# Attention with a joined query-key table and split-product scores, and another order of jobs in the state-space stage

### Which function is being tuned?

```python
x = x + mamba(layernorm(x))        # in_proj, conv, silu, x_proj, softplus, scan with 16 states, gate, out_proj
x = x + ffn(layernorm(x))          # 8 experts, top 2, capacity 80 of a sequence; hidden 1024, relu
x = x + attention(layernorm(x))
x = x + ffn(layernorm(x))

def attention(x):
    q, k, v = x @ w_q, x @ w_k, x @ w_v
    scores = where(causal, (q @ k.T) / sqrt(256), -inf)
    return softmax(scores) @ v
```

### What was edited?

In attention, w_q and w_k are multiplied with each other once, ahead of the first sequence; the scores are then the product of the normed input times this joined table (`G`, two jobs) with the normed input, and both products are split in high and low parts with three products each. The mask is added to the diagonal block alone. The norms are the other form that the state-space stage already uses: `bn_aggr` on VectorE, two small GpSimd operations, and the apply on ScalarE. The jobs of a sequence are spread over five turns in place of three, and A_RING has two empty places. The weight parts are no longer made in the first experts stage. In the state-space stage the same jobs stand beside other steps and in another order in the rings. Below, the removed engine orders of attention are left out (they stand in the kernel above), as are most of the moved steps of the state-space stage and TensorE's order, which is that of A_RING.

The diff:

```diff
-RING_JOBS = ("G3", "Z0", "U2", "T0", "O0", "T1", "U3", "I0", "O1", "I1", "G0", "Z1", "I2", "I3", "S", "RT0", "RT1",
-             "DA0", "DA1", "DA2", "DA3", "G1", "RL", "U0", "Z2", "U1", "G2", "Z3", "RP", "-")
-MM_JOBS = ("G3", "Z0", "U2", "T0", "O0", "T1", "U3", "I0", "I1", "O1", "G0", "Z1", "I2", "I3", "S", "RT0", "RT1",
-           "DA0", "DA1", "DA2", "DA3", "G1", "RL", "U0", "Z2", "U1", "G2", "Z3", "RP")
-ACT_JOBS = ("U2", "T0", "T1", "U3", "S", "RT0", "RT1", "DA0", "DA1", "DA2", "DA3", "U0", "U1")
-DVE_JOBS = ("G3", "Z0", "O0", "I0", "O1", "G0", "I1", "Z1", "I2", "I3", "G1", "RL", "Z2", "G2", "RP", "Z3")
+RING_JOBS = ("G3", "Z0", "U2", "O0", "T0", "T1", "U3", "I0", "I1", "O1", "G0", "Z1", "I2", "I3", "S", "RT0", "RT1",
+             "DA0", "DA1", "DA2", "DA3", "G1", "RL", "U0", "Z2", "U1", "G2", "RP", "Z3", "-")
+MM_JOBS = ("G3", "Z0", "U2", "O0", "T0", "T1", "U3", "I0", "I1", "O1", "G0", "Z1", "I2", "I3", "RT0", "RT1", "S",
+           "DA0", "DA1", "DA2", "DA3", "G1", "RL", "U0", "Z2", "U1", "G2", "RP", "Z3")
+ACT_JOBS = ("U2", "T0", "T1", "U3", "RT0", "S", "RT1", "DA0", "DA1", "DA2", "DA3", "U0", "U1")
+DVE_JOBS = ("G3", "Z0", "O0", "I0", "I1", "O1", "G0", "Z1", "I2", "I3", "G1", "RL", "Z2", "G2", "RP", "Z3")
...
-                        if s == 17 and has_first(turn + 1):
+                        if s == 16 and has_late(turn):
+                            prompt_rstd(pool, r.norm, turn - 2)
+                        if s == 22 and has_first(turn + 1):
                             prompt_rstd(pool, norm, turn + 1)
-                        if s == 17 and has_late(turn):
-                            prompt_rstd(pool, r.norm, turn - 2)
                         if s == 26 and has_first(turn):
                             softplus(pool, turn, par, 0)
-                        if s == 28 and has_first(turn):
+                        if s == 30 and has_first(turn):
                             softplus(pool, turn, par, 1)
-                        if s == 29 and has_first(turn):
                             softplus(pool, turn, par, 2)
-                        if s == 30 and has_first(turn):
+                        if s == 31 and has_first(turn):
                             softplus(pool, turn, par, 3)
                         if 1 <= s < 1 + NT * K and has_late(turn - 1):
...
+                            summed_copy(act, turn, row, 1)
                         if s == 19 and first:
                             delta_b(act, turn)
                         if s == 19 and late:
-                            route_turned(act, turn, 0)
                             route_turned(act, turn, 1)
-                        if s == 20 and first:
...
                             out_proj(pe, turn, 0)
                             out_proj(pe, turn, 1)
                         if s == 2 and first:
+                            turn_x(pe, turn, 0)
+                        if s == 3 and first:
...
 
 
-A_RING = (("P1", 1), ("P2", 1), ("P3", 1), ("O0", 1), ("O1", 1), ("O2", 1), ("O3", 1), ("T0", 0), ("T1", 0),
-          ("Q0", 0), ("Q1", 0), ("K0", 0), ("K1", 0), ("RT0", 1), ("RT1", 1), ("S0", 0), ("S1", 0), ("RL", 1),
-          ("S2", 0), ("S3", 0), ("RP", 1), ("P0", 0), ("V0", 0), ("V1", 0))
-A_ACT = (("V1", 1), ("P1", 1), ("P2", 1), ("P3", 1), ("Q0", 0), ("Q1", 0), ("K0", 0), ("K1", 0), ("RT0", 1),
-         ("RT1", 1), ("S0", 0), ("S1", 0), ("S2", 0), ("V0", 0), ("S3", 0), ("P0", 0))
-A_DVE = (("O0", 1), ("O1", 1), ("O2", 1), ("O3", 1), ("T0", 0), ("T1", 0), ("RL", 1), ("RP", 1))
-A_LAST, A_STEADY = 2, 4
+A_RING = (("T0", 1), ("P1", 2), ("O0", 2), ("RT1", 3), ("T1", 1), ("P2", 2), ("O1", 2), ("P3", 2), ("O2", 2),
+          ("O3", 2), ("RL", 3), ("G0", 1), ("G1", 1), ("V0", 1), (None, 0), ("V1", 1), ("RP", 3), (None, 0),
+          ("S0", 1), ("S1", 1), ("S2", 1), ("RT0", 2), ("P0", 1), ("S3", 1))
...
-        wq_hi, wk_hi, wv_hi, wq_lo, wk_lo, wv_lo = k.att_w
+        wq, wk, wv = k.att_raw
+        wqT, wkT = (sb(n, [P, NC, C]) for n in ("wqT", "wkT"))
+        wqk_hi, wqk_lo, wv_hi, wv_lo = (sb(n, [P, NC, C], F32R) for n in ("wqk_hi", "wqk_lo", "wv_hi", "wv_lo"))
...
+        r = Router(sb, sem, k, k.slots2, None, bank_of("RL"), bank_of("RP"), copies=2, norm=PromptNorm)
+        norm = PromptNorm(sb, sem, k, "norm")
...
-
-        def take_norm(dve, row, par):
-            wait_product(dve, row - 1, "T1")
-            norm_apply(dve, norm, x2[:, par], xn, row)
...
+        def joined_low(dve, row, par, m):
+            dve.wait_ge(g_hi.sem, g_hi.at(row, m + 1))
+            dve.tensor_tensor(gT_lo[:, par, m, :], bank_of(f"G{m}"), gT_hi[:, par, m, :].bitcast(F32),
                               ALU.subtract).then_inc(dve_took.sem, 1)
...
+        def weights_turned(pe):
+
+            pe.wait_ge(k.att_ld, 48)
+            for bank, tile in ((q_bank, wq), (k_bank, wk)):
+                for m in range(NC):
+                    for c in range(NC):
+                        mm = pe.transpose(bank[:, m * C + c * P:m * C + (c + 1) * P], tile[:, c, m * P:(m + 1) * P], k.ident[:])
+                mm.then_inc(w_turned, 1)
+
+        def weights_joined(pe):
+
+            pe.wait_ge(w_copied, 2)
+            for c in range(NC):
+                for m in range(NC):
+                    mm = pe.matmul(qk_bank[:, c * C:(c + 1) * C], wqT[:, m, c * P:(c + 1) * P], wkT[:, m, :],
+                                   start=(m == 0), stop=(m == NC - 1))
+            mm.then_inc(w_joined, 1)
+
+        def weights_copied(act):
+            act.wait_ge(k.att_ld, 48)
+            act.activation(wv_hi[:], wv, ACT.Copy).then_inc(w_hi, 1)
+            for n, (dst, bank) in enumerate(((wqT, q_bank), (wkT, k_bank))):
+                act.wait_ge(w_turned, n + 1)
+                act.activation(dst[:].rearrange("p m c -> p (m c)"), bank, ACT.Copy).then_inc(w_copied, 1)
+            act.wait_ge(w_joined, 1)
+            act.activation(wqk_hi[:].rearrange("p k c -> p (k c)"), qk_bank, ACT.Copy).then_inc(w_hi, 1)
+
+        def weights_low(dve):
+            dve.wait_ge(w_hi, 2)
+            dve.tensor_tensor(wqk_lo[:].rearrange("p k c -> p (k c)"), qk_bank,
+                              wqk_hi[:].rearrange("p k c -> p (k c)").bitcast(F32), ALU.subtract).then_inc(w_lo, 1)
+            dve.tensor_tensor(wv_lo[:], wv, wv_hi[:].bitcast(F32), ALU.subtract).then_inc(w_lo, 1)
+
+        def take_norm(act, row, par):
+            wait_product(act, row - 1, "T1")
+            prompt_apply(act, norm, x2[:, par], xn, row)
+
+        def route_apply(act, row, par):
+            act.wait_ge(r.sent.sem, r.sent.at(row - 2, 16 * NT * K))
+            prompt_apply(act, r.norm, x3[:, par], r.xn[:, par, :, 0:C], row)
...
-        def project(pe, row, par, which, m):
-            bank = job_bank(pe, row, f"{which}{m}")
+        def join(pe, row, par, m):
+            bank = job_bank(pe, row, f"G{m}")
             wait_taken(pe, row, "T1")
-            high, low = {"Q": (wq_hi, wq_lo), "K": (wk_hi, wk_lo)}[which]
+            if m == 0 and isinstance(row, int) and row == 0:
+                pe.wait_ge(w_lo, 2)
             for c in range(NC):
                 ws = slice(m * P, (m + 1) * P)
-                pe.matmul(bank, high[:, c, ws], xnT_hi[:, par, c, :], start=(c == 0), stop=False)
-                pe.matmul(bank, high[:, c, ws], xnT_lo[:, par, c, :], start=False, stop=False)
-                mm = pe.matmul(bank, low[:, c, ws], xnT_hi[:, par, c, :], start=False, stop=(c == NC - 1))
+                pe.matmul(bank, wqk_hi[:, c, ws], xnT_hi[:, par, c, :], start=(c == 0), stop=False)
+                pe.matmul(bank, wqk_hi[:, c, ws], xnT_lo[:, par, c, :], start=False, stop=False)
+                mm = pe.matmul(bank, wqk_lo[:, c, ws], xnT_hi[:, par, c, :], start=False, stop=(c == NC - 1))
...
         def scores(pe, row, par, i):
-            bank, ks = job_bank(pe, row, f"S{i}"), slice(0, (i + 1) * P)
-            wait_taken(pe, row, "K1")
-            pe.matmul(bank[:, ks], k.identb[:], k.future[:, T - (i + 1) * P:], start=True, stop=False)
+
+            bank, ks, ts = job_bank(pe, row, f"S{i}"), slice(0, max(i + 1, 2) * P), slice(i * P, (i + 1) * P)
+            wait_taken(pe, row, "G1")
+            pe.matmul(bank[:, ts], k.identb[:], k.future[:, T - P:], start=True, stop=False, skip_group_check=True)
             for c in range(NC):
-                mm = pe.matmul(bank[:, ks], qT[:, par, c, i * P:(i + 1) * P], kT[:, par, c, ks], start=False, stop=(c == NC - 1))
+                pe.matmul(bank[:, ks], gT_hi[:, par, c, ts], xnT_hi[:, par, c, ks], start=False, stop=False, skip_group_check=True)
+                pe.matmul(bank[:, ks], gT_hi[:, par, c, ts], xnT_lo[:, par, c, ks], start=False, stop=False, skip_group_check=True)
+                mm = pe.matmul(bank[:, ks], gT_lo[:, par, c, ts], xnT_hi[:, par, c, ks], start=False, stop=(c == NC - 1),
+                               skip_group_check=True)
...
             @block.gpsimd
             def _(pool):
```

(127 more changed lines are left out.)

269 lines of the change are left out of this document (95 added, 174 removed).

### Where does the old version spend its time?

One profiled execution on the slowest core, in us unless ns is written; L12 is line 12 of the kernel. 1 busy time (PEld: TensorE's weight loads), 2 busy tenths in 40 slices (PEclk: granted clock), 3 DMA queues, 4 the chain that ended last, 5 costly groups with the idle time before them and its releaser, 6 DMA issues. The chain is left out here.

```text
span 3155.6 us, 54327 instructions
## 1 busy us (share of the span) xinstructions
PE 2858.2 (91%) x16976; PEld 2264.3 (72%) x16992; DVE 2343.5 (74%) x4219; ACT 1762.2 (56%) x3333; POOL 2186.9 (69%) x1405
## 2 busy tenths in 40 slices
PE   6899989999899898999965999997999995999998
PEld 3566656666566665666655999997777774999998
DVE  3898889889898898888983666665566664666675
ACT  4776767667676677666743545543333333455453
POOL 3889988988889888899875656653244434566564
PEclk8999999999999999999987999999999997999999
DMA  5131221112211221112225554542222222545452
GB/s 160 67 116 56 83 76 63 51 61 83 73 51 50 77 83 70 42 56 76 76 111 169 120 118 123 121 109 54 68 94 91 95 92 94 121 120 121 111 125 40
DMA packets 192660, 281.60 MB, mean 89 GB/s; under 512 B 35943, under 2 KB 164622, under 8 KB 184264
## 3 DMA queue, kind: packets, MB, share of 16 engines
q1 hardware_dynamic: 157128, 236.31, 22.9%
q0 software_dynamic: 35328, 42.76, 7.6%
HBM read 197.28 MB, written 94.72 MB: 93 GB/s over the span
## 5 line engine op out<-in xcount | busy, mean ns | idle before, releaser
L627 POOL TENSOR_TENSOR dbu<-du,bb 128x1024 f32<-128x1024 f32 x512 | 1197.4, 2361 | 66.1 <-DVE hs L780 62.9
L780 DVE TENSOR_TENSOR_SCAN hs<-da,dbu 128x1024 f32<-128x1024 f32 x512 | 1145.5, 2275 | 48.8 <-POOL dbu L627 20.6
L715 ACT ACTIVATE da<-delta 128x512 f32<-128x512 f32 x1024 | 571.5, 595 | 272.5 <-DVE hs L780 252.0
L885 PEld LDWEIGHTS yT<-ident,hs 128*128 128x128 f32 x4096 | 495.2, 148 | 164.0 <-issue 113.9
L885 PE MATMUL yT<-ident,hs 128*128 128x128 f32 x4096 | 546.5, 286 | 29.0 <-DVE hs L780 28.8
L1399 POOL TENSOR_TENSOR ffn_w_lo<-ffn_w,ffn_w_hi 128x512 fp32r<-128x512 f32 x240 | 325.1, 1380 | 100.5 <-ACT ffn_w_hi L1394 100.4
L1479 PE MATMUL ffn_ybank<-ffn_w_hi,ffn_hT_hi 128*128 128x256 f32 x1280 | 364.4, 285 | 0.7 <-DVE ffn_hT_lo L1467 0.7
L1481 PE MATMUL ffn_ybank<-ffn_w_hi,ffn_hT_lo 128*128 128x256 f32 x1280 | 359.4, 281 | 0.0
L1480 PE MATMUL ffn_ybank<-ffn_w_lo,ffn_hT_hi 128*128 128x256 f32 x1280 | 359.1, 281 | 0.0
L1445 PE MATMUL ffn_hbank<-ffn_rowsT_hi,ffn_w_hi 128*128 128x320 f32 x1024 | 339.0, 331 | 3.8 <-DVE ffn_rowsT_lo L1433 2.3
L1456 ACT ACTIVATE ffn_hT_hi<-ffn_hbank,ffn_b 128x320 fp32r<-128x320 f32 x512 | 268.9, 526 | 113.1 <-PE ffn_hbank L1447 113.1
(11 more groups left out here) (242 smaller groups left out, 5226.4 us busy)
## 6 DMA issues: line engine op xcount, KB each, us to landing
bb<-b_rows SPq DMA_DIRECT2D x64, 1024.0 KB, 4.6
ffn_w<-L_ffn_W SPq DMA_DIRECT2D x60, 1024.0 KB, 6.5
slots<-empty SPq DMA_DIRECT2D x40, 530.0 KB, 6.9
ffn_rows<-slots SPq DMA_DIRECT2D x32, 662.5 KB, 4.9
a_x<-x_after_mamba SPq DMA_DIRECT2D x32, 512.0 KB, 5.8
xt<-L_attn_a_x SPq DMA_DIRECT2D x16, 512.0 KB, 4.1
x<-L_attn_a_x SPq DMA_DIRECT2D x16, 512.0 KB, 4.0
x_after_mamba<-x SPq DMA_DIRECT2D x16, 512.0 KB, 2.9
```

What stands on the lines that cost most here:

```text
L627: pool.tensor_tensor(dbu[:, s % DEEP], du[:, dt, :].unsqueeze(1).to_broadcast([P, SN, T]), bb[:, q * SN:(q + 1) * SN, :], ALU.mult).then_i ...
L715: ins = act.activation(da[:, s % 2, i, :], delta[:, par, dt, :], ACT.Exp, scale=-float(q * SN + i + 1))
L780: dve.tensor_tensor_scan(flat[0], flat[1], flat[2], 0.0, ALU.mult, ALU.add).then_inc(scanned.sem, 1)
L885: mm = pe.matmul(yT[:, j * P:(j + 1) * P], hs[:, s % DEEP, i, j * P:(j + 1) * P], k.ident[:], start=False, stop=(q == QS - 1 and i == SN - ...
```

### How long did it take before?

| | before |
|---|---|
| time, median of 3 runs (range) | 3157.81 us (3155.26 to 3159.54) |
| profiled execution: its own time / its span | 3157.39 / 3155.6 us |
| mean granted TensorE clock of the profiled execution | 0.954 |
| busy share of the span: PE, PEld, DVE, ACT, POOL | 91, 72, 74, 56, 69 % |

### What did the forecast say?

The prediction took TensorE to bound attention and VectorE and GpSimd, each 88% busy, to share the state-space stage. Attention's 4.5 us times 16 rows is 72 us: 3158 - 72 + 4 - 4 = 3086 us, range 3050 to 3116.

### Faster or slower?

Change in run time: -3.2%.

| | before | after |
|---|---|---|
| time, median (range) | 3156.53 us (3148.87 to 3159.54) | 3054.60 us (3052.18 to 3055.06) |
| ratio, 95% interval | | 0.9679 (0.9661 to 0.9697) |
| span of the profiled execution | 3155.6 us | 3053.2 us |
| mean granted TensorE clock | 0.954 | 0.961 |

The account below looks back on a forecast made before the run.

Parts of the forecast that it names:

- TensorE is the limit in attention: Attention stage: TensorE, busy 46.25 of 50 us, was said to set the row of 25 us.
- The size of the cut, 3.3 us a row,: Attention: TensorE loses 3.3 us a row through 12 fewer projection matmuls (2.6 us), split score passes and a shorter mask (0.3).
- what the staging gives back: Attention: deeper staging and norm applies moved to ScalarE return about 1.2 of TensorE's 1.9 us idle time a row.
- VectorE and ScalarE stay below the new row, so the applies' place is free: Attention: VectorE (15.7 us a row) loses eight applies, ScalarE (9.4) gains them; both stay below the new 20.5 us.
- 4 us more for the table made ahead of the stage and for filling and draining: Attention: building the joined table ahead, and filling and draining over more turns, give 4 us back.
- 4 us less from the state-space order: State-space stage: nothing is taken out; another order of jobs can win or lose, taken as 4 us of gain.

### Why the time fell by 102 us where 71 were forecast

The main cause is in attention, where a row went from 25.47 to 19.07 us and the stage from 452.1 to 354.0 us. Half of that is the new staging (the jobs of a sequence spread over five turns in place of three) together with the norms' applies on ScalarE, and half is less work for TensorE, which shortened nothing in the one order of the old staging that was tried. The 102 us came out within the stated range, but in part by luck: one term was too small, and the step that made TensorE the limit did not hold. What the runs measured per row (one sequence) of attention; "new" work means the joined table and split scores:

| staging | applies of the norms | TensorE's work | us a row | kernel us |
|---|---|---|---|---|
| old | VectorE | old (kernel before) | 25.47 | 3156.5 |
| old | VectorE | new | 26.17 | 3162.6 |
| old | ScalarE | new | 32.54 | 3259.8 (one run) |
| new | VectorE | new | 21.82 | 3099.4 |
| new | ScalarE | old | 22.29 | 3102.3 (one run) |
| new | ScalarE | new (the change) | 19.07 | 3054.6 |

Point by point:

- **"TensorE is the limit in attention"** was wrong as it was meant. It was busy 46.25 of 50 us, but with the joined table and split scores put into the old staging the row didn't shorten at all (26.17 us), and TensorE's idle time grew from 1.9 to 4.6 us a row. A busy share of 92% did not say that a cut in work would pay. TensorE was the limit only once the change had also taken its waits for the other engines away.
- **The size of the cut, 3.3 us a row,** was right. With TensorE's old work put back into the changed kernel a row takes 3.2 us more, and with the joined product made twice 2.62 us more where 2.6 had been computed. This cost was read from the difference between two widths (391 and 279 ns for 512 and 256 columns), not from the mean. The Trainium skill, page "TensorE: Matmul & The Clock Gate", section "Back-to-back issue gap", gives N/2.4 + 2.5 ns for the gap of a single matmul; by it a pass of 512 columns would occupy 216 ns, an estimate from the page, and the doubling measured 218. For a stream of weight loads and matmuls the same section gives about 131 ns at 512 columns; the 12 passes here stand in such a stream, and the measured 218 ns decide.
- **The step that failed is what the staging gives back.** I took 1.2 of 1.9 us of idle time. The staging and the applies on ScalarE gave 3.2 us a row: from 25.47 to 22.29 at equal work. All the idle time of 1.9 us went. The other 1.3 us were hidden in busy time (23.5 us a row before, 22.2 with the old work in the new staging): part of it is the clock, which is 0.97 over that stretch before and 1.00 after, since a pause of 1.7 us was followed by nearly 4 us at a mean of 0.58 in some rows (in another, after 1.65 us, it was not); 3% of 23.5 us is 0.7 us, an estimate. What the other 0.6 us are I can't show; the runs only bound them. The missed 2 us are 30 us over the 15 row periods, the size of the whole miss of 31. Counted by stage, attention gave 98.1 us where 68 were forecast: the row periods 96 in place of 72, and the filling and draining 2 less where 4 more had been allowed.
- **"VectorE and ScalarE stay below the new row, so the applies' place is free"** held only as far as it went. Putting the applies back on VectorE in the new staging costs 2.75 us a row and 45 us in all, with VectorE only 76% busy. Moving them to ScalarE in the old staging, in the form with two GpSimd operations, costs 6.4 us a row, for there TensorE waits for each of the two norms. So the move pays only beside the new staging. The staging pays without the move, from 26.17 to 21.82 us a row with the new work, and more with it. How the 3.2 us split between the two at the old work wasn't measured.
- **4 us more for the table made ahead of the stage and for filling and draining** was wrong in sign: outside the 15 row periods the stage takes 68.0 us, and took 70.0.
- **No term for the first experts stage.** From its first transpose to the first load of attention it takes 497.0 us and took 499.6. It no longer makes the high and low parts of the attention weights, the only change in its code, and the other kernels without them take 496.7 to 497.4.
- **4 us less from the state-space order** had no chain of work behind its size, and the runs bound the term without fixing it. With the old order put back alone the kernel took 3056.9 us, 2.3 us more than the changed one, but the intervals of the two ratios overlap. The first experts stage begins at 1701.2 and 1701.4 us in the two traces with the old order, and between 1693.7 and 1699.9 in the six with the new one, a gain of 1.3 to 7.7 us. In the changed kernel's trace the last scan step starts 9.3 us earlier than before, but 7.3 us are lost in the handover: the last sequence's norm is ready sooner, and then its apply waits for the sends of the sequence before it, which read the same buffer. This wait is 24.6 us (before, the same apply waited 18.0 us, for GpSimd's norm), and 24.3 to 24.7 in all six traces with the new order:

```profile
L190 ACT ACTIVATE r_xn<-x,r_norm_shift,r_norm_rstd 128x256 f32<-128x256 f32 x4 | 2.1, 589 | 24.6 <-DMA slots<-r_xn,r_send 24.6
```

  That is read from the trace of the changed kernel (groups, 1640 to 1700 us). That a second buffer would give the 7.3 us back is not shown; no run with one was made.

### What carries over to other kernels?

Before counting on a cut in the busiest engine's work, list that engine's waits in one period: if it waits for the same neighbours every time, the cut may turn into longer waits (here 2 us less busy time and 2.7 us more idle time in a row), and spreading the jobs over more turns may have to come with it. Price a matmul by the difference between two widths of it, and count idle time dearer than it looks where the trace shows a lower clock behind it. A faster stage end can be lost again (here 7.3 of 9.3 us) where the next step waits for transfers out of a single buffer: look at what each last job of a stage waits for.

### What did the hardware show that I had not expected?

In the kernel before, a pause of TensorE of 1.7 us was followed by a granted clock of half for most of the next 4 us, while the same wait in the next row, a pause of 1.65 us, was followed by the full clock. Over the old stretch, with 14.4 of 190 us idle, the mean clock was 0.97; with the applies on VectorE in the new staging, 22.3 of 190 us were idle in pauses of up to 1.6 us and it was 1.00; in the slowest arrangement, with waits of up to 2.7 us, it was 0.83. So idle time alone doesn't tell the clock; it has to be read from the trace. An apply of 128x256 float32 takes 591 ns on ScalarE against 410 to 425 on VectorE. The Trainium skill, page "ScalarE: Activation LUTs", section "What ACT_TABLE_LOAD costs", gives 186 ns + 0.833 ns an element and 93 ns for each per-partition operand; for 256 elements and two such operands that is an estimate of 585 ns, and the trace agrees.
